# Single transfers for keys, values, outputs and attnT; u, v1 and network vectors packed into the array

### What is the reference?

```python
# layer 1
U = (mu @ W_dec + b_dec).reshape(B, IN_DIM + 1, K)
param = jnp.einsum('bik,kj->bij', U, V)
out = jnp.einsum('bsd,bde->bse', x, param[:, :-1, :]) + param[:, -1, :][:, None, :]
# layer 2
kx = modulated_linear(x, s, k_aff_w, k_aff_b, k_w, k_b).reshape(B, N, H, D)
scores = jnp.einsum('bnhd,bnjd->bnhj', kx, kx) / math.sqrt(D)
out = jnp.einsum('bnhj,bnjd->bnhd', jax.nn.softmax(scores, axis=-1), kx).reshape(B, N, F)
out = modulated_linear(out, s, o_aff_w, o_aff_b, o_w, o_b)
# layer 3
m = x + _mlp_ln(memory_state, ...)[:, None, :]     # the same for noise (n) and resource (r)
cat = jnp.concatenate([w[0]*h, w[1]*t, w[2]*m, w[3]*n, w[4]*r, w[5]*s], axis=-1)
return _mlp_ln(cat, int_W1, int_b1, int_W2, int_b2, int_g, int_be)
```

### What was edited?

- The keys go to DRAM as two stores (one for each half of kxb, each after its own half) in the layout of kt, and come back in one transfer; the values have a DRAM tensor, a store and a load of their own. The attention output goes out in one transfer and comes back as attnT in one.
- On the value side the partitions of vt and of the weights become (head, sample) instead of (sample, head), so the softmax writes es, and ScalarE writes osb, with the sample innermost.
- The u products go to four column groups of the array (32 output partitions each), and the v1 products to four row groups, with u1 as 128 x 128 instead of 30 x 512. V and the last factor's bias lie in the array's four row groups.
- The network vectors are split into three bf16 parts, stored and read back into rows 32 to 55 of the tables, 256 columns for each block of samples. They enter with the one-hot product, whose rows 32 to 55 are constant; the f32 product with `ind` and GpSimd's copy of `ind` are gone.

```diff
-                    after(sp, d_or, v - 1, 32)
-                    for b in range(CB):
-                        sp.dma_start(av_dram[b].rearrange("h d s -> d h s"), av[16 * b:16 * b + 16, :, :]
-                                     ).then_inc(d_ow, 16)
+                    after(sp, d_or, v - 1, 16)
+                    sp.dma_start(av_dram.rearrange("h d b s -> (d b) h s"), av[:, :, :]).then_inc(d_ow, 16)
...
+                    sp.dma_start(attnT[:, :, :], av_dram.rearrange("(f h) d b s -> (h d) f (b s)", f=2)
+                                 ).then_inc(d_or, 16)
+                if a is not None:
+                    after(sp, d_kt, a - 1, 16)
                     for f in range(2):
-                        sp.dma_start(attnT[:, f, :].rearrange("p (b s) -> p b s", s=S),
-                                     av_dram[:, 8 * f:8 * f + 8, :, :].rearrange("b h d s -> (h d) b s")
-                                     ).then_inc(d_or, 16)
-                if a is not None:
-                    after(sp, a_kxb, a, 2)
-                    after(sp, d_vt, a - 1, 16 * CB)
-                    after(sp, d_kt, a - 1, 16 * CB)
-                    for f in range(2):
-                        sp.dma_start(kv_dram[8 * f:8 * f + 8].rearrange("d h b s -> (d h) (b s)"), kxb[:, f, :]
-                                     ).then_inc(d_kvw, 16)
-                    after(sp, d_kvw, a, 32)
+                        sp.wait_ge(a_kxb, 2 * a + f + 1)
+                        sp.dma_start(k_dram[:, 8 * f:8 * f + 8].rearrange("b d h s -> (d h) b s"),
+                                     kxb[:, f, :].rearrange("p (b s) -> p b s", s=S)).then_inc(d_kw, 16)
+                    after(sp, d_vt, a - 1, 16)
+                    sp.dma_start(v_dram.rearrange("(f d) h b s -> (d h) f (b s)", f=2), kxb[:, :, :]).then_inc(d_vw, 16)
+                    after(sp, d_kw, a, 32)
                     after(sp, a_kc, a - 1, 2)
-                    for b in range(CB):
-                        sp.dma_start(kt[16 * b:16 * b + 16, :, :], kv_dram[:, :, b, :]).then_inc(d_kt, 16)
+                    sp.dma_start(kt[:, :, :], k_dram.rearrange("b d h s -> (b d) h s")).then_inc(d_kt, 16)
+                    after(sp, d_vw, a, 16)
                     after(sp, a_vc, a - 1, 2)
-                    for b in range(CB):
-                        sp.dma_start(vt[16 * b:16 * b + 16, :, :], kv_dram[:, :, b, :].rearrange("d h s -> h d s")
-                                     ).then_inc(d_vt, 16)
+                    sp.dma_start(vt[:, :, :], v_dram.rearrange("d h b s -> (h b) d s")).then_inc(d_vt, 16)
...
-                    for q in range(CB):
+                    for z in range(2):
                         for k in range(2):
-                            ins = mm(P2[0:32, S * q:S * q + S], u_all[:, k, K1 * (CB * a + q):K1 * (CB * a + q) + 32],
-                                     x0[:, k, S * q:S * q + S],
-                                     start=(k == 0), stop=(k == 1))
+                            for r in range(4):
+                                q = 2 * r + z
+                                ins = mm(P2[32 * r:32 * r + 32, S * z:S * z + S], u_all[:, k, K1 * (CB * a + q):K1 * (CB * a + q) + 32],
+                                         x0[:, k, S * q:S * q + S], start=(z == 0 and k == 0), stop=(z == 1 and k == 1),
+                                         skip_group_check=True)
...
-                        ins = mm(P01[:, 512 * o:512 * o + 512], v1[:, 128 * o:128 * o + 128], u1[:, :],
-                                 start=True, stop=True)
+                        for r in range(4):
+                            q = slice(32 * r, 32 * r + K1)
+                            ins = mm(pp[:, 512 * r + 128 * o:512 * r + 128 * o + 128], v1[q, 128 * o:128 * o + 128], u1[q, :],
+                                     start=(o == 0), stop=(o == 1), skip_group_check=True)
...
                     for o in range(2):
-                        q = 3 * D + 128 * o
+                        q = 3 * D + D * d + 128 * o
                         mm(ph[:, 512 * o:512 * o + 512], tables[:, q:q + 128], onehot[:, :], start=False, stop=False,
                            skip_group_check=True)
-                    after(pe, g_ind, d)
-                    for o in range(2):
-                        mm(ph[:, 512 * o:512 * o + 512], vec_rows[:, 128 * o:128 * o + 128], ind[:, :],
-                           start=False, stop=False, skip_group_check=True)
...
-                tt(es[:, h, :].rearrange("p (q j) -> p q j", j=NH), sc,
-                   nm[:, h, :].unsqueeze(2).to_broadcast([128, 32, NH]), ALU.add).then_inc(v_sub, 1)
+                tt(es[:, h, :].rearrange("p (i j b) -> p i j b", i=4, b=CB),
+                   pk[:, 512 * h:512 * h + 512].rearrange("p (i b j) -> p i j b", i=4, b=CB),
+                   nm[:, h, :].rearrange("p (i b) -> p i b", b=CB).unsqueeze(2).to_broadcast([128, 4, NH, CB]), ALU.add
+                   ).then_inc(v_sub, 1)
```

More of the change, by code:

```diff
@@ L64, in build @@
         ug = sb("ug", [128, 2, B])
-        u_last = sb("u_last", [K1, B])
-        v1 = sb("v1", [K1, D])
+        u_last = sb("u_last", [128, B // 4])
+        v1 = sb("v1", [128, D])
         kwT = sb("kwT", [128, 2, D])
@@ L73, in build @@
         w2 = sb("w2", [128, 2, D])
-        tables = sb("tables", [24, 4 * D], BF16)
+        tables = sb("tables", [56, 3 * D + NC * D], BF16)
         b2_parts = sb("b2_parts", [3, D], BF16)
         last_gb = sb("last_gb", [128, 2, D])
-        vec_rows = sb("vec_rows", [B, D])
+        eye24 = sb("eye24", [56, CB])
         pw_idx = sb("pw_idx", [128, NC * NT], I32)
@@ L91, in build @@
         x0 = sb("x0", [128, 2, N])
-        u1 = sb("u1", [K1, N])
+        u1 = sb("u1", [128, N // 4])
         ys = sb("ys", [128, 2, N])
@@ L124, in build @@
         idx_rows = sb("idx_rows", [24, N], I32)
-        onehot = sb("onehot", [24, N], BF16)
-        ind = sb("ind", [B, N])
+        onehot = sb("onehot", [56, N], BF16)
         hid = sb("hid", [128, 2, N])
@@ L140, in build @@
         bdec = xnT[:, 1, 0:60].rearrange("p (a k) -> p a k", a=2)
-        bdec_last = xnT[0:K1, 1, 64:65]
+        bdec_last = xnT[:, 1, 64:65]
         aw = xnT[:, 1, 72:78]
@@ L165, in build @@
         parts3 = flat(hnT[0:3, :, :]).bitcast(BF16).rearrange("p (s c) -> p s c", s=2)
-        parts3l = ind[0:3, :].bitcast(BF16)
+        parts3l = tT[0:3, 1, :].bitcast(BF16)
+        vec_src = gtm[0:B, 1, 0:D]
+        vec_parts = gtm[0:B, 0, 0:3 * D // 2].bitcast(BF16).rearrange("p (s c) -> p s c", s=3)
         b2src = x2k[32:33, 0, :]
@@ L174, in build @@
         P0, P1, P2 = pp[:, 0:512], pp[:, 512:1024], pp[:, 1024:1536]
-        kv_dram = nc.dram_tensor("kv_dram", [HD, NH, CB, S], F32, kind="Internal").ap()
-        av_dram = nc.dram_tensor("av_dram", [CB, NH, HD, S], F32, kind="Internal").ap()
+        k_dram = nc.dram_tensor("k_dram", [CB, HD, NH, S], F32, kind="Internal").ap()
+        v_dram = nc.dram_tensor("v_dram", [HD, NH, CB, S], F32, kind="Internal").ap()
+        av_dram = nc.dram_tensor("av_dram", [NH, HD, CB, S], F32, kind="Internal").ap()
+        vec_dram = nc.dram_tensor("vec_dram", [3, B, D], BF16, kind="Internal").ap()
         x1_dram = nc.dram_tensor("x1_dram", [128, NC, 2 * N], F32, kind="Internal").ap()
         s_cond = sem("conditioning_loaded"); s_load = sem("layers_loaded"); s_late = sem("late_loads"); s_wdec = [sem(f"w_dec_part{i}") for i in range(4)]
-        s_const = sem("constants_set"); s_tab = sem("tables_moved")
+        s_const = sem("constants_set"); s_tab = sem("tables_moved"); s_vec = sem("vec_parts_stored")
         s_settled = sem("settled")
@@ L267, in build @@
             (affT[:, 0, :], t["kaffT"]), (affT[:, 1, :], t["oaffT"]), (cols[:, :], t["cols"]),
-            (bdec_last, t["bdec_last"]), (ident[:, :], t["ident"]))
+            *((bdec_last[32 * r:32 * r + K1, :], t["bdec_last"]) for r in range(4)), (ident[:, :], t["ident"]))
         layer_loads = (
             (batch_eye[:, :], t["batch_eye"]), (w_down[:, :, 0:H0], t["down"]), (bdec, t["bdec"]),
-            (w_up[:, 0:D], t["up"]), (kwT[:, :, :], t["kwT"]), (owT[:, :, :], t["owT"]), (v1[:, :], t["V"]))
+            (w_up[:, 0:D], t["up"]), (kwT[:, :, :], t["kwT"]), (owT[:, :, :], t["owT"]), *((v1[32 * r:32 * r + K1, :], t["V"]) for r in range(4)))
         DEC_PARTS = ((0, 8), (8, 16), (16, 23), (23, K1))
@@ L297, in small_tables @@
                 sp.wait_ge(vs_parts, 1)
+                sp.dma_start(vec_dram.rearrange("s b j -> b s j"), vec_parts).then_inc(s_vec, 16)
                 for s in range(3):
[L299 to L302, removed]
+                    p5, p3 = (parts5[:, s, :], parts3[:, s, :]) if s < 2 else (parts5l, parts3l)
+                    for r, n, p in ((5 * s, 5, p5), (15 + 3 * s, 3, p3)):
+                        sp.dma_start(tables[r:r + n, 0:3 * D], p[:, 0:3 * D]).then_inc(s_tab, 16)
+                        sp.dma_start(tables[r:r + n, 3 * D:].rearrange("p (c j) -> p c j", j=D),
```

(79 more changed lines are left out.)

22 lines of the change are left out of this document (12 added, 10 removed).

### What does the profiler show before the change?

How to read it: one execution, slowest core, us unless ns; L and a number is a source line. 1 busy time by engine, 2 the same in 40 slices (tenths; PEclk the granted TensorE clock), 3 DMA queues, 4 the chain that set the end, 5 groups by cost and what they waited for, 6 DMA issues and landing times.

```text
span 750.4 us, 9428 instructions
## 1 busy us (share of the span) xinstructions
PE 555.6 (74%) x3698; PEld 299.4 (40%) x3698; DVE 348.3 (46%) x606; ACT 291.9 (39%) x433; POOL 191.2 (25%) x159
## 2 busy tenths in 40 slices
PE   1986595149987898789868986898789865876672
PEld 1663352034434353435343534353435343423331
DVE  0454355325532854285428542854285416522622
ACT  0002950095129422942294229422942293210110
POOL 1020322000420452045204520452045204224202
PEclk9998878577798899889988998899889967986997
DMA  9702123220351044204520442044104410310000
GB/s 327 222 29 68 47 62 80 66 80 1 85 134 63 3 114 134 63 3 113 134 64 4 112 134 65 3 113 133 36 4 113 134 35 32 85 56 0 29 0 28
DMA packets 83826, 56.43 MB, mean 75 GB/s; under 512 B 72738, under 2 KB 73710, under 8 KB 83398
## 3 DMA queue, kind: packets, MB, share of 16 engines
q1 hardware_dynamic: 79494, 39.30, 20.2%
q0 software_dynamic: 3712, 12.59, 5.5%
q10 hardware_dynamic: 576, 3.95, 1.3%
HBM read 38.99 MB, written 16.78 MB: 74 GB/s over the span
## 4 chain that ended last, share of the span: by engine, by line
PE 46%; DVE 17%; ACT 16%; DMA 9%; issue 6%; SPq 5%; POOL 1%; POOLq 0%; DVEq 0%; ACTq 0%
ACT bd L807 10%; PE ph L598 7%; PE ph L535 5%; PE ph L648 5%; SPq L346 4%; DMA kv_dram<-kxb 4%; PE pp L671 4%; DMA kt<-kv_dram 3%; PE pk L570 2%; PE pp L723 2%; PE pp L708 2%; PE ph L736 2%; PE pk L548 2%; DVE stats L1022 2%; DVE x2T L1125 2%
## 5 line engine op out<-in xcount | busy, mean ns | idle before, releaser
L548 PE MATMUL pk<-bd,kc 128*32 128x128 f32 x1024 | 45.6, 352 | 66.2 <-issue 33.8
L384 POOL TENSOR_SCALAR ve<-mv 128x4 f32<-128x4 f32 x24 | 5.6, 235 | 312.1 <-DVE mv L1026 311.8
L822 ACT ACTIVATE bd<-vc,ownrow 128x512 f32<-128x512 f32 x128 | 81.5, 710 | 0.0
L807 ACT ACTIVATE bd<-kc,ownrow 128x512 f32<-128x512 f32 x128 | 79.9, 708 | 0.0
L548 PEld LDWEIGHTS pk<-bd,kc 128*32 128x32 f32 x1024 | 39.8, 144 | 78.3 <-issue 47.6
L417 POOL TENSOR_TENSOR demod<-demod,neghalf 128x32 f32<-128x32 f32 x8 | 43.4, 5426 | 45.9 <-DVE demod L958 45.9
L1063 DVE SCALAR_TENSOR_TENSOR hid<-tT,ph 128x1024 f32<-128x1024 f32 x8 | 9.8, 1221 | 80.5 <-ACT tT L858 80.5
L535 PE MATMUL ph<-attnT,owT 128*128 128x512 f32 x64 | 39.4, 772 | 6.5 <-DVE h L1032 6.5
L648 PE MATMUL ph<-w,hid 128*128 128x256 f32 x128 | 39.9, 439 | 4.7 <-DVE hid L1063 4.7
L894 ACT ACTIVATE kxb<-kx,cols 128x512 f32<-128x512 f32 x16 | 10.7, 714 | 82.0 <-DVE kx L1163 82.0
L598 PE MATMUL ph<-hnT,w 128*128 128x512 f32 x64 | 34.5, 690 | 6.0 <-DVE hnT L1178 5.5
(11 more groups left out here) (184 smaller groups left out, 1052.4 us busy)
## 6 DMA issues: line engine op xcount, KB each, us to landing
xin<-in_x SPq DMA_DIRECT2D x8, 512.0 KB, 4.8
x_dram<-x SPq DMA_DIRECT2D x8, 512.0 KB, 3.4
kv_dram<-kxb SPq DMA_DIRECT2D x16, 256.0 KB, 2.9
kt<-kv_dram SPq DMA_DIRECT2D x64, 64.0 KB, 2.8
vt<-kv_dram SPq DMA_DIRECT2D x64, 64.0 KB, 2.9
av_dram<-av SPq DMA_DIRECT2D x64, 64.0 KB, 2.2
attnT<-av_dram SPq DMA_DIRECT2D x16, 256.0 KB, 4.6
x1r<-x_dram SPq DMA_DIRECT2D x8, 512.0 KB, 4.0
```

The source lines that it names most:

```text
L548: ins = mm(pk[32 * r:32 * r + 32, o:o + 128], kc[:, (SH * h + s) // 2, 16 * pair:16 * pair + 32], bd[:, h, s, :], start=(i == 0 and pair = ...
L807: fn(bd[:, h, :, 16 * b:16 * b + 16].rearrange("p (q z) x -> p q z x", z=2), kc[:, 16 * h:16 * h + 16, :].rearrange("p q (z x) -> p q z x" ...
L822: fn(bd[:, h, :, 16 * b:16 * b + 16], vc[:, SH * h:SH * h + SH, :], ACT.Copy, scale=ownrow[:, b:b + 1]).then_inc(a_bv, 1)
```

### How fast was the old version?

| what | before |
|---|---|
| median of 3 runs | 752.64 us (750.3 to 756.94) |
| profiled execution, its time | 752.21 us |
| profiled execution, its span | 750.4 us |
| PE busy | 555.6 us (74%) |
| DVE busy | 348.3 us (46%) |
| ACT busy | 291.9 us (39%) |
| POOL busy | 191.2 us (25%) |
| chain that ended last | PE 46%; DVE 17%; ACT 16%; DMA 9%; issue 6%; SPq 5% |
| DMA packets, under 512 B | 83826, 72738 |

### What was predicted before the run?

A chain of eight nearly equal steps through several engines, none busy throughout, was taken as the bound. Savings of 28 us (TensorE products) plus 21 us (key path) minus 7.5 us costs, about 41 us, gave 711 us, range 698 to 729.

### What happened to the run time?

Change in run time: -6.0%.

The changed kernel takes 707.63 us in the median (four runs, 707.36 to 709.35), beside 752.28 us for the kernel before in the same comparison. The ratio is 0.9403 with a 95% interval of 0.9357 to 0.9449. The profiled execution took 707.56 us, its span is 705.8 us.

A forecast was written before the change was run, and what follows sets the result against it.

The forecast's parts named there:

- Key path: From kxb through DRAM to the loaded keys: one load replaces eight issues and a last transfer; net 2.6 us a step, 21 us.
- the 1.2 us taken back: On the key path: the store's 256-byte pieces and the values' store ahead of the load cost 1.2 us a step.
- u and v1: TensorE's u and v1 products run at the packed value products' pace, saving 0.9 us and 1.4 us a step.
- The vectors' product: TensorE's per-sample vector products vanish; transposes behind also wait for x1, so 1.1 us of their 1.9 us counts as saved.
- The costs: Subtracted from the savings, 7.5 us: splitting the vectors, setup, strided softmax operands and a lower granted clock.
- Splitting the vectors: VectorE's splitting of the vectors in three costs some 2.5 us, once on the chain.
- The 1 us of setup: Added setup work was counted as a cost of 1 us.
- The softmax operands: Strided operands in the softmax cost time; counted together with a lower granted clock as some 4 us.
- A lower clock: A lower granted clock costs time; counted together with strided softmax operands as some 4 us.

### Why was the prediction right, and which of its steps were not?

The forecast was 711 us, in a range of 698 to 729; 707.63 us were measured. The main cause is that each of the eight steps' chains became shorter in two places: the keys come back 22.5 us sooner in sum (95.3 to 72.8 us from the end of kxb, ScalarE's last work on the keys before the store, to kc, its first copy of the loaded keys), and the part from there to x1, VectorE's sum over the v1 products, takes 13.3 us less (345.0 to 331.7 us). The kernel with the new transfers alone took 736.65 us, beside 752.72 us before. The kernel with the packed products and vectors alone took 732.52 us. With everything changed but the key load cut back into eight transfers, it took 718.55 us.

**Key path: 21 us forecast, 22.5 measured.** The step said that one load of 4.0 us replaces eight issues and a last transfer, and that the smaller pieces of the store and the values' store take back 1.2 us. A middle step went from 12.95 to 9.88 us, 3.1 us for the 2.6 forecast. The load took 5.15 us there, not 4.0; the store took 4.66 us, and it was the 1.2 us taken back and a separate issue of 0.6 us that weren't there. The reason given was half of it: with eight loads in the new layout the eight stretches sum to 83.2 us, so one load for eight is worth 10.4 us. The other 12.1 us go with the layout and the stores, most of it with cheaper issues: one of a contiguous load took 0.42 us and one of 256-byte runs 0.61 us.

**u and v1: 2.3 us a step forecast, 2.5 measured on these products.** At the pace of the value products, u was to take 1.0 us and took 0.58; v1 was to take 0.5 and took 0.70. The Trainium skill, page "TensorEngine Tiling (Array Packing)", section "Theoretical Speedup", gives up to four times where a dimension is at most 32. The trace stays within it: 1.91 to 0.58 us is 3.3 times, 1.91 to 0.70 us is 2.7 times. Not all of it reached x1: the seven stretches gave 13.3 us and not 17.8. One part is seen: the products of attnT grew from 39.4 to 44.6 us in sum. In a middle step TensorE had a granted clock of 0.63 during them and 0.76 before the change, after stretches in which it was busy for 8.3 of 11.4 us and 7.9 of 11.1 us.

**The vectors' product: this step failed.** It counted 1.1 us in each of six steps, because the transposes behind the product wait for x1 as well. They do start 0.9 us earlier (1.36 us after x1 starts, 2.24 before), but the stretch from x1 to kx, VectorE's product that makes the keys, took 7.97 us for 7.68 before, and took the same 7.97 us when the product was put back. What the step overlooked is VectorE behind GpSimd. VectorE's product of xn and pwgb, which stands ahead of tT and kx, now starts just after GpSimd's add into x2k and takes 3.38 us for 1.21. It was the packed u and v1 that brought it there: with them x1 to kx takes 7.97 us, with the vectors' product put back and with the old transfers too, and with the new transfers alone it takes 7.69 us. With the add moved to the end of GpSimd's step the product took 1.22 us, x1 to kx 6.79 us, and the kernel 703.32 us. So the add's place cost 1.2 us a step, and without it x1 to kx is 0.9 us shorter than before, near the 1.1 forecast. That these 0.9 us are the removed product is read from the start of the transposes; no run has both the add moved and the product put back. The Trainium skill, page "SBUF — State Buffer", section "SBUF: two separate sides", says that VectorE and GpSimd share a pair of ports as an exclusive lock, which a VectorE operation with two SBUF inputs needs against a GpSimd operation that reads SBUF, and which the first to start holds for its whole length. The trace agrees for this pair: the product began 0.24 us after the add and ended 1.1 us after its end, while a VectorE sum with an operand in PSUM ran beside the add in 1.22 us. It does not agree for GpSimd's power of demod, which reads SBUF and takes 5.42 us: VectorE's ys product, with both inputs in SBUF, began 0.94 us before the end of it and took its usual 1.22 us. There the measurement decides, and the wait is not one for every GpSimd operation.

**The costs: 7.5 us forecast.** Splitting the vectors was to cost 2.5 us once, and the stretch with it grew by 2.6 us. The 1 us of setup is not seen: the start up to the first kxb became 3.8 us shorter, but it lies between 59.3 and 64.3 us in the eight profiles, whatever the edit. The softmax operands cost nothing on the chain: the sum over the weights went from 0.68 to 1.07 us, but the product behind it waited for GpSimd's multiplication of attnT in both kernels and ended 0.55 us after it in both (1.65 us long before, 1.26 us after). A lower clock was feared, and over the whole span the mean granted clock went from 0.856 to 0.869. A stretch that had taken 12.5 us at a clock of 0.59 in the profile of before took 8.0 us, which brought 4.5 us that the sum didn't hold. No run tells whether the change had a part in that.

So the total was met because the sizes of the key path (22.5 us for 21) and of the array packing (13.3 us in seven stretches for 16.1) were near. The rest was luck: the missing gain of the vectors' product was made good by 5 us of costs that didn't come and by the 4.5 us of the clock.

### What carries over to other kernels?

When work on a chain that passes through several engines becomes shorter, lay the operations of VectorE and GpSimd beside each other as they will then stand: here an add that had held up one VectorE product by 0.6 us came to hold up another by 2.2 us a step, 1.2 of them on the chain, and moving it to where VectorE idles or reads PSUM gave 4.3 us. Before moving such an operation, look also at which engine's fixed order stands behind its new neighbour: moved a little less far, the same add made landed keys wait for up to 1.4 us a step, and the kernel took 717.37 us, of which that wait explains only a part. Many small transfers on a chain cost their issues one after the other (0.61 us each here for scattered pieces, 0.42 us for contiguous ones), so look at both: here one load for eight gave 10.4 us, and the new layout in DRAM with its stores 12.1 us.

### What did the runs show of the hardware that was not expected?

VectorE's normalisation with a single tensor operand in SBUF, 0.35 us for each of its four instructions, was held up by GpSimd's add nearly as much as the two-operand product was: 3.34 us for 1.38 us. GpSimd's power of demod, 5.42 us long and only 32 elements wide, ran beside VectorE's normalisation of x and left it at its 1.38 us, and beside the two-operand ys product and left it at its 1.22 us.

The same 25 matmuls took 12.4 us or 7.7 us by their granted clock (0.59 or 1.00). This befell one step of the kernel before and two steps of the kernel with the new transfers alone, the two kernels with unpacked u and v1 products, and none of the 36 steps from the third to the eighth in the profiles of the six kernels with packed ones. Each costs 4.7 us, as much as a term of the sum. One profile of each kernel is too little to call the packing the reason, and no run here tells what chooses the step.
